# Output and last-head products alternating per pair of node tiles, and turned nodes copied ahead of the next normalisation, in a four-layer graph network

### What is the reference?

```python
def L2(x, adj):                                   # layer "2"
    q, k, v = (heads(x @ W.T + b) for W, b in ((Wq, bq), (Wk, bk), (Wv, bv)))
    logits = q @ k.T / sqrt(32) + log(clip(adj, 1e-8, None))
    out = merge(softmax(logits) @ v) @ Wo.T + bo
    return layer_norm(x + out, gamma, beta)       # mean and variance over the 256 features

def L3(hidden, adjacency):                        # layer "3"
    normed = layernorm(hidden, g1, b1)
    q, k, v = (heads(normed @ W + b) for W, b in ((Wq, bq), (Wk, bk), (Wv, bv)))
    w = softmax(q @ k.T / sqrt(32) + (2 * adjacency - 1)) * (0.25 + 0.75 * adjacency)
    w = w / max(w.sum(-1), 1e-6)
    hidden = hidden + merge(w @ v) @ Wo + bo
    h2 = layernorm(hidden, g2, b2)
    return hidden + gelu(h2 @ Wf1 + bf1) @ Wf2 + bf2
```

### What was edited?

In `output_products` each pair of tiles gets its output products and then its last-head products at once, where two pairs of output products went ahead of four tiles of last-head products; VectorE's adds follow that order. ScalarE copies the first half of `y3_t` after the seventh normalisation step of layer 2 and of `h_t` after the second of layer 3, and VectorE copies that of `h_t` ahead of the last pair's variance. The second half of `y3_t` is turned after the first `q3` product unit, that of `h_t` after six of eight `ff1` units. The last two `proj0` tiles move behind the first turning of `y3_t`. In layer 2 the bounding of the mask (the maximum with 1e-8) is regrouped: none behind the first two parts, two behind each of the last two; in layer 3 `make_mask3` stands one part later. The first graph's startup (not shown) splits `proj0` in the same way.

```diff
@@ -100,6 +100,7 @@
 BANKS, PREVIOUS = bank_plan()
 EARLY_EXPS = {2: {3: 0}, 3: {3: 1}, 4: {3: 2}, 5: {3: 3}, 6: {2: 4}}
 EARLY_MASKS = {2: 0, 4: 1}
+BOUNDED_AFTER = {2: (0,), 3: (1,), 4: (2,), 5: (3,), 6: (4, 5), 7: (6, 7)}
 EPS = 1e-5
 AUG_DMAS = 6
 AUG_COUNT = 16 * 2 * AUG_DMAS
@@ -113,13 +114,13 @@
     ("y2_t", range(2), "AD"), ("q2.0", range(1), "D"), ("k2.0", range(1), "D"),
     ("y2_t", range(2, 4), "AD"), ("q2.0", range(1, 2), "D"), ("k2.0", range(1, 2), "D"),
     ("q2.1", range(2), "D"), ("k2.1", range(2), "D"), ("v2", range(4), "A"),
-    ("o2", range(2), "D"), ("z2", range(4), "D"), ("o2", range(2, 4), "D"), ("z2", range(4, 8), "D"),
-    ("x_t", range(4), "A"), ("key0", range(2), "A"), ("proj0", range(8), "A"),
-    ("y3_t", range(2), "AD"), ("q3.0", range(1), "D"), ("k3.0", range(1), "D"),
-    ("y3_t", range(2, 4), "AD"), ("q3.0", range(1, 2), "D"), ("k3.0", range(1, 2), "D"),
+    *(unit for i in range(4) for unit in (("o2", range(i, i + 1), "D"), ("z2", range(2 * i, 2 * i + 2), "D"))),
+    ("x_t", range(4), "A"), ("key0", range(2), "A"), ("proj0", range(6), "A"),
+    ("y3_t", range(2), "AD"), ("proj0", range(6, 8), "A"), ("q3.0", range(1), "D"), ("y3_t", range(2, 4), "AD"),
+    ("k3.0", range(1), "D"), ("q3.0", range(1, 2), "D"), ("k3.0", range(1, 2), "D"),
     ("q3.1", range(2), "D"), ("k3.1", range(2), "D"), ("v3", range(4), "A"),
-    ("o3", range(2), "D"), ("z3", range(4), "D"), ("o3", range(2, 4), "D"), ("z3", range(4, 8), "D"),
-    ("h_t", range(2), "AD"), ("ff1", range(8), "A"), ("h_t", range(2, 4), "AD"), ("ff1", range(8, 16), "A"),
+    *(unit for i in range(4) for unit in (("o3", range(i, i + 1), "D"), ("z3", range(2 * i, 2 * i + 2), "D"))),
+    ("h_t", range(2), "AD"), ("ff1", range(6), "A"), ("h_t", range(2, 4), "AD"), ("ff1", range(6, 16), "A"),
 ]
 
 PART_UNITS = [(0, 0, 0), (0, 1, 0), (0, 0, 1), (0, 1, 1), (1, 0, 0), (1, 0, 1), (1, 1, 0), (1, 1, 1)]
@@ -620,21 +621,22 @@
 
             def output_products(b, layer, n):
 
-                for half in range(2):
-                    pe.wait_ge(o_normal, b * 8 + layer * 4 + 3 + half)
-                    for i in (2 * half, 2 * half + 1):
-                        bank = free_bank("o" + n, i)
-                        for j in range(2):
-                            t = 2 * i + j
-                            nc.tensor.matmul(ps[:, bank, j * D:(j + 1) * D], y_tile(0, t), w["o" + n][:, 0, :],
-                                             start=True, stop=False)
-                            last = nc.tensor.matmul(ps[:, bank, j * D:(j + 1) * D], y_t[0:P - DK, 1, t * P:(t + 1) * P],
-                                                    w["o" + n][0:P - DK, 1, :], start=False, stop=True)
-                        last.then_inc(lin_done, 1)
-                    if half == 0:
+                for i in range(4):
+                    half = i // 2
+                    if i % 2 == 0:
+                        pe.wait_ge(o_normal, b * 8 + layer * 4 + 3 + half)
+                    bank = free_bank("o" + n, i)
+                    for j in range(2):
+                        t = 2 * i + j
+                        nc.tensor.matmul(ps[:, bank, j * D:(j + 1) * D], y_tile(0, t), w["o" + n][:, 0, :],
+                                         start=True, stop=False)
+                        last = nc.tensor.matmul(ps[:, bank, j * D:(j + 1) * D], y_t[0:P - DK, 1, t * P:(t + 1) * P],
+                                                w["o" + n][0:P - DK, 1, :], start=False, stop=True)
+                    last.then_inc(lin_done, 1)
+                    if i == 0:
                         pe.wait_ge(o_out, att(b, layer, (0, H - 1), 1, 1))
                     rows_in = slice(2 * DK * half, 2 * DK * (half + 1))
-                    for t in range(4 * half, 4 * half + 4):
+                    for t in (2 * i, 2 * i + 1):
                         bank = free_bank("z" + n, t)
                         nc.tensor.matmul(ps[:, bank, 0:D + 1], o_raw[1][rows_in, t % 4 * P:(t % 4 + 1) * P],
                                          w_last[rows_in, layer, :], start=True, stop=True).then_inc(lin_done, 1)
@@ -863,14 +865,20 @@
                 for layer, (group, ready, base) in enumerate(((y, y_ready, b * T), (x_hat, normal, b * 2 * T))):
                     n = "23"[layer]
                     for half in range(2):
-                        if layer or half:
+                        if layer + half == 1:
                             pe.wait_ge(ready, base + (half + 1) * (T // 2))
                             for i in (2 * half, 2 * half + 1):
                                 turn("y" + n + "_t", i, group)
+                        if (layer, half) == (1, 0):
+                            next_values(b, range(6, 8))
                         for i in (2 * half, 2 * half + 1):
                             wait_emptied(pe, b, "y" + n + "_t", i)
                         for name in ("q" + n, "k" + n):
                             features_by(name + ".0", half, w[name], half, 0)
+                            if (name, half) == ("q3", 0):
+                                pe.wait_ge(ready, base + T)
+                                for i in range(2, 4):
+                                    turn("y3_t", i, group)
                     for name in ("q" + n, "k" + n):
                         for half in range(2):
                             features_by(name + ".1", half, w[name], half, 1)
@@ -878,16 +886,23 @@
                     output_products(b, layer, n)
                     if layer == 0:
                         next_keys(b)
-                        next_values(b, range(T))
-
-                for half in range(2):
-                    pe.wait_ge(normal, b * 2 * T + T + (half + 1) * (T // 2))
-                    for i in (2 * half, 2 * half + 1):
-                        turn("h_t", i, x_hat)
-                    for i in (2 * half, 2 * half + 1):
-                        wait_emptied(pe, b, "h_t", i)
-                    for f in range(F):
-                        features_by("ff1", half * F + f, wf1, half, f)
+                        next_values(b, range(6))
+
+                pe.wait_ge(normal, b * 2 * T + T + T // 2)
+                for i in range(2):
+                    turn("h_t", i, x_hat)
+                for i in range(2):
+                    wait_emptied(pe, b, "h_t", i)
+                for f in range(F):
+                    if f == 6:
+                        pe.wait_ge(normal, b * 2 * T + 2 * T)
+                        for i in range(2, 4):
+                            turn("h_t", i, x_hat)
+                    features_by("ff1", f, wf1, 0, f)
+                for i in range(2, 4):
+                    wait_emptied(pe, b, "h_t", i)
+                for f in range(F):
+                    features_by("ff1", F + f, wf1, 1, f)
                 for i in range(4):
                     wait_emptied(pe, b, "ff1", (i // 2 + 1) * F - 1)
                     nodes_by("ff2", i, lambda f, t: hidden[f // 4][:, f % 4, t * P:(t + 1) * P], wf2, F)
...
@@ -1063,10 +1081,8 @@
                     if layer == 0:
                         empty_turn(b, "y2_t", 0)
                     for u, (g, q_or_k, half) in enumerate(PART_UNITS):
-                        if u == 2:
+                        if u == 2 - layer:
                             empty_turn(b, "y" + n + "_t", 1)
-                        if layer and u == 0:
-                            empty_turn(b, "y3_t", 0)
                         if layer and u == 2:
                             adjacency_exp(b, 7)
                         if layer and u == 4:
@@ -1113,15 +1129,18 @@
                             elif place in (2, 3):
                                 act.wait_ge(g3_ready, b * T + 3)
                                 next_key(b, place - 2)
-                            if 3 <= place < 7:
+                            if place == 6:
+                                empty_turn(b, "y3_t", 0)
+                            if place in (3, 4, 5, 7):
+                                first = 6 if place == 7 else 2 * place - 6
                                 act.wait_ge(g3_ready, b * T + (4 if place < 5 else 5))
-                                next_values(b, range(2 * place - 6, 2 * place - 4))
-                            if layer and i == 2:
+                                next_values(b, range(first, first + 2))
+                            if layer and i == 1:
                                 empty_turn(b, "h_t", 0)
 
                 for i in range(2 * F):
                     half, f = i // F, i % F
-                    if i == F:
+                    if i == 6:
                         empty_turn(b, "h_t", 1)
                     empty(b, "ff1", i, hidden[f // 4][:, f % 4, half * HALF:(half + 1) * HALF], ACT.Gelu,
                           bias=bf1[:, f:f + 1])
...
@@ -1227,11 +1249,9 @@
             def add_products(b, layer, i):
 
                 n = "23"[layer]
-                if i % 2 == 0:
```

(35 more changed lines are left out.)

### What does the profiler show before the change?

The page is one execution under the profiler, slowest core; times in us unless marked ns, Lnnn a source line. Parts: engine busy times, 40 slices in busy tenths (PEclk is TensorE's granted clock), DMA queues, the critical chain, the costliest instruction groups (busy, mean ns, idle before and its releaser), DMA issues. The chain is left out here.

```text
span 4340.7 us, 70018 instructions
## 1 busy us (share of the span) xinstructions
PE 4041.1 (93%) x21296; PEld 2193.5 (51%) x21296; DVE 2902.9 (67%) x5252; ACT 2176.2 (50%) x3846; POOL 1828.8 (42%) x1019
## 2 busy tenths in 40 slices
PE   7998999989999899999999999999999999999999
PEld 6534465444754447544475434744357443574435
DVE  3787637876378764787547875478755777457783
ACT  3365533655336653466534665246643466435663
POOL 1174602755026550365503654036640456304572
PEclk9999999999999999999999999999999999999999
DMA  3201102011020110201102011120111101111010
GB/s 111 75 14 33 46 16 74 10 33 46 26 64 10 34 45 27 64 9 34 45 31 60 9 35 46 33 57 8 35 48 35 52 7 36 50 37 48 7 35 13
DMA packets 97521, 162.47 MB, mean 37 GB/s; under 512 B 24672, under 2 KB 48736, under 8 KB 97120
## 3 DMA queue, kind: packets, MB, share of 16 engines
q1 hardware_dynamic: 97120, 157.59, 12.4%
HBM read 83.25 MB, written 8.39 MB: 21 GB/s over the span
## 5 line engine op out<-in xcount | busy, mean ns | idle before, releaser
L1544 POOL TENSOR_TENSOR region_p<-region_p,mask 128x1024 f32<-128x1024 f32 x592 | 1388.8, 2360 | 418.5 <-ACT region_p L973 416.6
L1279 DVE TENSOR_REDUCE row_max_bf<-ps 128x1 bf16<-128x1024 f32 x832 | 1014.8, 1223 | 143.7 <-PE ps L742 129.5
L763 PE MATMUL ps<-region_p,shelf 128*64 128x512 f32 x4096 | 1052.6, 595 | 11.9 <-ACT o_raw L998 11.9
L973 ACT ACTIVATE region_p<-ps 128x512 f32<-128x512 f32 x1184 | 647.2, 595 | 381.0 <-PE ps L714 380.8
L714 PE MATMUL ps<-region_q,region_k 97*64 97x512 bf16 x4096 | 662.4, 383 | 33.1 <-DVE region_p L1265 26.5
L1265 DVE TENSOR_TENSOR region_p<-ps,mask 128x512 f32<-128x512 f32 x864 | 552.9, 682 | 99.1 <-ACT ps L969 98.9
L742 PE MATMUL ps<-region_k,region_q 96*64 96x512 bf16 x3712 | 575.3, 380 | 14.6 <-DVE row_max_bf L1275 14.6
L1554 POOL TENSOR_TENSOR rstd<-var_eps,minus_half 128x2 f32<-128x2 f32 (+1 forms) x160 | 122.7, 767 | 1033.3 <-DVE var_eps L1198 1033.3
L969 ACT ACTIVATE ps<-ps 128x512 f32<-128x512 f32 x864 | 464.7, 580 | 146.2 <-PE ps L714 137.5
L714 PEld LDWEIGHTS ps<-region_q,region_k 97*64 97x64 bf16 x4096 | 227.7, 108 | 432.4 <-DVE region_p L1265 175.9
L742 PEld LDWEIGHTS ps<-region_k,region_q 96*64 96x64 bf16 x3712 | 200.6, 109 | 449.3 <-issue 401.1
(11 more groups left out here) (172 smaller groups left out, 5061.9 us busy)
## 6 DMA issues: line engine op xcount, KB each, us to landing
mask<-in_adj SPq DMA_DIRECT2D x64, 512.0 KB, 7.4
mask<-in_adj_t SPq DMA_DIRECT2D x64, 512.0 KB, 3.4
y_t<-o_raw SPq DMA_DIRECT2D x224, 64.0 KB
region_q<-region_p SPq DMA_DIRECT2D x192, 64.0 KB, 2.0
region_k<-region_p SPq DMA_DIRECT2D x192, 64.0 KB, 2.0
region_q<-mask_exp SPq DMA_DIRECT2D x192, 64.0 KB, 2.0
region_k<-mask_exp SPq DMA_DIRECT2D x192, 64.0 KB, 2.0
x_in<-in_x SPq DMA_DIRECT2D x9, 1024.0 KB, 5.9
```

The source lines that it names most:

```text
L763: last = nc.tensor.matmul(ps[64 * c:64 * c + 64, VALUE_BANK, :], values_and_one, probs[:, t % RING, c * HALF:(c + 1) * HALF], start=(t == ...
L973: nc.scalar.activation(probs[:, t % RING, c * HALF:(c + 1) * HALF], scores_t, ACT.Exp, scale=DK ** -0.5).then_inc(exp_done, 1)
L1279: nc.vector.tensor_reduce(row_max_bf[i][:, t:t + 1], flat[:, pair_of(h[1], t) * HALF:(pair_of(h[1], t) + 2) * HALF], AX.X, ALU.max)\
L1544: nc.gpsimd.tensor_tensor(p, p, mask[:, t, :], ALU.mult).then_inc(masked_pool, 1)
```

### What were the times without the change?

| what | value |
| --- | --- |
| time, median of 3 runs | 4344.94 us (4344.41 to 4345.4) |
| profiled execution: its own time, its span | 4342.47 us, 4340.7 us |
| TensorE matmul (PE) busy | 4041.1 us, 93% |
| VectorE (DVE) busy | 2902.9 us, 67% |
| ScalarE (ACT) busy | 2176.2 us, 50% |
| GpSimd (POOL) busy | 1828.8 us, 42% |
| mean granted clock of TensorE | 0.986 |
| waits of the products of line 616 for line 1173's copy (VectorE) | 51.7 us, 21 times, longest 3.7 |
| the same for line 931's copy (ScalarE) | 31.0 us, 10 times, longest 3.6 |
| the same for line 1170's copy (VectorE, `y2_t`) | 14.7 us, 7 times, longest 2.1 |

### What was predicted before the run?

TensorE was taken as the bound, busy 4041.1 of 4340.7 us; only its waits could shrink. 1.5 + 6.5 + 4 = 12 us a graph, 96 us in eight, gave 4249 us; predicted 4250 us, range 4205 to 4300.

### Faster or slower?

Run time went down by 1.8%.

The changed kernel takes 4266.73 us (median; 4264.31 to 4270.63), the kernel before 4344.85 us in the same comparison: the ratio is 0.9821, with a 95% interval of 0.9809 to 0.9833, or 78 us less. It lies in the predicted range, 17 us above the predicted 4250 us.

The account below looks back on a forecast made before the run.

Parts of the forecast that it names:

- First joint: Start of layer 2's attention: mask bounds moved behind VectorE's copy recover about 1.2 us of wait; 1.5 us net a graph.
- slow products: Products at reduced speed behind TensorE's waits: 1.7 us recovered part of the time entering layer 2, some entering the feed-forward.
- Second joint: Start of layer 3's attention: q3 starts near 2497, its second half near 2502; 6.5 us net a graph.
- give-back: Start of layer 3's attention: longer hi and lo copies and mask builds behind them lose a little, within 6.5 us net.
- Third joint: Feed-forward: normalisation some 2 us sooner, 3.70 us wait about 2.5 us shorter, 0.98 us wait gone; 4 us net a graph.
- The way to the other side: VectorE's normalisations are the limit; delayed first maxima make each joint cost 1.5 us net: 4357 us; chance of slower 0.05.

### Why the time fell, and where the prediction missed

The main cause is that TensorE no longer waits for the turned nodes. Its waits for the copies of `y_t` were 51.7, 31.0 and 14.7 us over the launch and are 11.6, 1.2 and 6.3 us, 78 us less, while its busy time stayed at 4041 to 4044 us; the median fell from 4344.85 to 4266.73 us. (That both differences are 78 us is partly chance: other waits and the busy time moved too, the largest being the wait for the key difference, 15 us more.) The prediction named TensorE as the bound, and the starts of layer 2's attention, of layer 3's and of the feed-forward as the three joints of each graph where it waits, and they are where the time came from. No single part carries it: with the copies of the first halves put back behind the last normalisations the kernel took 4292.93 us, with the old order of output and last-head products 4290.82 us, with the second turnings put back 4275.89 us, and with the regrouped mask bounds undone 4270.22 us. These come to 63 us and not to 78, as the parts overlap: with the second turnings put back, for example, the wait for q3's second half was back at 2.7 us, but the wait for the key difference fell from 3.5 to 1.6 us.

**First joint (start of layer 2): forecast 1.5 us a graph, measured 2.83.** The wait of VectorE's copy shrank by the forecast 1.2 us (2.10 to 0.90 us). The slow products behind it vanished wholly in this trace (3.60 to 1.98 us for four), where the prediction counted them part of the time and took something off for bounds ahead of the first maxima; layer 2's heads lost nothing (133.21 to 133.23 us). By the whole kernel's time the term is smaller: with the bounds put back it took 4270.22 us, only 3.5 us more, which is within the scatter of the runs. The wait of 2.1 us came back in full, but the slow products only in three of eight graphs, and layer 3's heads were 1.2 us shorter.

**Second joint (start of layer 3): forecast 6.5 us, measured 1.8 with the heads behind it.** This is the step that failed, and the term that was mis-sized is the give-back. Counted from layer 2's first output product, q3's second half was forecast 7.1 us sooner and came 6.5 us sooner (38.64 to 32.16 us), so that step held. Its first half was forecast 3.1 us sooner and came 1.8 us sooner: two value products of the next graph went from ahead of the turning to behind it, but the turning hardly moved (25.26 to 25.15 us), since the alternating order costs TensorE 1.6 us ahead of it. The prediction had no term for that.

The give-back was to come from the parts of q and k and the mask builds behind them, "a little". They gave back 1.9 us at once: from q3's second half to the first score product it took 14.07 us instead of 12.16. The first head's DMAs need the low parts of q and k that VectorE makes, four in all. Before, two of the three mask builds ahead of the fourth and a ScalarE exponential had run by the time q3's second half began. The change let q3's second half start ahead of them, so two builds of 1.2 us and the exponential between them now came between that start and the fourth low part; it ended 7.30 us behind the start instead of 5.36. TensorE then waited 3.51 us for the key difference instead of 1.60. Behind that wait its granted clock was 0.59, the 1.2 GHz level for most of that stretch, where the same stretch had 1.00 before, and layer 3's heads grew from 132.25 to 135.05 us. The run that shows it put the second of these builds and the exponential behind the fourth parts: the wait fell to 1.51 us, the heads to 132.74 us, the joint from 46.22 to 44.23 us, and the kernel to 4236.42 us, 30 us under the changed one. The traces of the other kernels fit: in the four with a wait of 3.5 us the heads' median is 133.9 to 135.1 us, in the four with 1.5 to 1.6 us it is 132.25 to 132.74 us. Whether the build or the exponential counts more was not tried.

The Trainium skill, "TensorE: Matmul & The Clock Gate", section "What's actually happening", says that the throttled state is the default and that activity releases it, with two states of 1.2 and 2.4 GHz. The traces agree on the levels: 0.59 and 0.63 in stretches that lie partly at the lower one, 1.00 between them.

**Third joint (start of the feed-forward): forecast 4 us, measured 5.8.** VectorE's first reciprocal came 3.09 us behind the first output product instead of 4.83, so 1.7 us sooner, near the forecast 2 us. The first wait fell by 2.05 us (3.70 to 1.65; forecast about 2.5), the second (0.98 us) vanished, as forecast. Mis-sized were the slow products: all of them went, not some. Before, the 8.3 us around the first wait had a granted clock of 0.59; afterwards the stretch around it had 1.00. The early start of the normalisation matters only through this joint: with the old product order it took 45.98 us instead of 43.14. The second joint did not move (46.30 us, with the change 46.22): there the old order made TensorE wait 1.72 us for the normalisation before the turning, but let its own work end 1.6 us sooner. On the kernel before, the new product order alone gave 7.3 us.

**The way to the other side** was VectorE's chain as the true limit, with adds and bounds that delay the first maxima and 1.5 us lost at each joint. It did not come about in layer 2, but it is what part of the second joint showed: VectorE's order of work set the end there once TensorE was early. Its 4357 us count the 1.5 us once a graph; at each of three joints they would make 4381 us.

The sum: 12 us a graph forecast, 10.4 us measured over the three joints and the heads. The first and the third joint gave 3.1 us more than forecast, the second 4.7 us less. That the total came so near is in part luck, as these errors cancel. Slow products also went at the joints and came back in layer 3's heads: the mean granted clock moved from 0.986 to 0.987 only. The first graph's start, 2.35 us later, was in no term. No run changed it alone, but the three kernels whose startup makes the value products (`proj0`) in one piece reach its first mark at 159.1 to 159.7 us, the five that split them as the change does at 160.3 to 162.6 us.

### What carries over to other kernels?

When a wait of the bounding engine is taken out, follow the chain one consumer further: list what the other engines have queued between the new, earlier start and the next thing that the bounding engine needs, and put side work (here mask builds and an exponential) behind the parts that feed it. Side work that was done by the end of the old wait may now stand behind it. Price a wait together with the products at the lower clock that may follow it: here a wait longer by 1.9 us cost 4.7 us. One part of a change can be worth little alone and more with the others: the new product order gave 7.3 us on the kernel before, and taking it out of the changed kernel cost 24 us. And an order that feeds one engine sooner can hold up another: at the second joint this one cost TensorE what it won on VectorE.

### What did the runs show of the hardware?

A wait of the same length was followed by slow products in some graphs and not in others. Before the change, 2.1 us at the first joint were followed by four products in 3.6 us in six of eight graphs, in 2.9 us in the last and in 1.98 us, at full speed, in the first; with only the mask's bounds put back in the changed kernel the same 2.1 us were followed by slow products in three of eight. In the kernel before, a wait of 2.71 us at the second joint was followed by four products in 1.98 us; with the second turnings put back in the changed kernel the same 2.71 us were followed by 3.4 to 3.7 us in five graphs and 1.98 us in two. So whether a wait costs clock as well depends on more than its length, and shifting the work by a few us moves the low stretches to other places of the graph.
